# Token MLP products as three float32r products of rounded high parts and remainders

## The diff under test

Each operand of the two MLP products is split into a high part, rounded to float32r, and a remainder (also float32r). A product becomes three: high by high, high by remainder, remainder by high, summed in PSUM. In the down product the high and low weights lie side by side, so that one product of 512 columns and one of 256 do the three. The weights are split once in the set-up. ScalarE computes GELU twice from PSUM, once rounded and once into a float32 ring of four, and VectorE subtracts the two. The normalised values overwrite their input, the steps on VectorE and GpSimd are cut finer and come in another order, and the PSUM banks of the down product become a ring of two, one sequence each. The transposed feed-forward weights are stored to memory in the set-up and loaded again at the start of attention.

```diff
--- before.py
+++ after.py
@@ -106,6 +106,8 @@
         residual = nc.dram_tensor("residual", [B, T, D], F32, kind="Internal").ap()
         mixed = nc.dram_tensor("mixed", [B, T, D], F32, kind="Internal").ap()
         attended = nc.dram_tensor("attended", [B, T, D], F32, kind="Internal").ap()
+        kept_gu = nc.dram_tensor("kept_gu", [P, HALVES, 2 * FF], F32, kind="Internal").ap()
+        kept_dn = nc.dram_tensor("kept_dn", [P, FFT_, D], F32, kind="Internal").ap()
 
 
         ident = sb("ident", [P, P])
...
         ONE_DOWN = 1.0 - 2.0 ** -23
 
 
+
+        mlp_stack = ExitStack()
+        mb = sb_in(mlp_stack)
+        w1h = mb("w1h", [P, HALVES, HID], F32R)
+        w1l = mb("w1l", [P, HALVES, HID], F32R)
+        w2hl = mb("w2hl", [P, HIDT, 2, D], F32R)
 
         spec_stack = ExitStack()
         spectrum = spec_stack.enter_context(nc.sbuf_tensor("spectrum", [P, HALVES, MC, B], F32))
...
@@ -234,6 +244,11 @@
                 sp.dma_start(rope_sin[:, :], c["rope_sin"]).then_inc(loaded_tables, 16)
                 sp.wait_ge(loaded_tables, 16 * TABLES)
                 sp.wait_ge(loaded_embed, 16 * EMBED)
+                sp.wait_ge(w_evacuated, TILES)
+                sp.wait_ge(pads_set, 1)
+                sp.dma_start(kept_gu, w_gu_t[:, :, :]).then_inc(w_kept, 16)
+                sp.dma_start(kept_dn, w_dn_t[:, :, :]).then_inc(w_kept, 16)
+                sp.wait_ge(w_kept, 32)
 
             @block.scalar
             def _(act):
...
@@ -266,12 +281,16 @@
                 act.wait_ge(setup_chain, 21)
                 nc.scalar.activation(phase_cs[:, D:2 * D], reduced[:, :], ACT.Sin)
                 nc.scalar.activation(phase_cs[:, 0:D], folded[:, :], ACT.Sin).then_inc(act_chain, 1)
+                act.wait_ge(loaded_mlp, 32)
+                nc.scalar.copy(w1h[:, :, :], w1[:, :, :]).then_inc(mlp_high, 1)
+                nc.scalar.copy(w2hl[:, :, 0, :], w2[:, :, :]).then_inc(mlp_high, 1)
                 act.wait_ge(loaded_weights, 16 * WEIGHTS)
 
...
@@ -369,9 +388,14 @@
                 v.tensor_copy(small[:, 0:1], small[:, 1:2]).then_inc(quantised, 1)
                 quantise(rows_dn[:, :, :].rearrange("p h f -> p (h f)"), NDN)
                 v.tensor_copy(small[:, 0:1], small[:, 1:2]).then_inc(quantised, 1)
+                dve.wait_ge(pads_set, 1)
                 for n, (dst, src) in enumerate(moves()):
                     dve.wait_ge(w_transposed, n + 1)
                     v.tensor_copy(dst, src).then_inc(w_evacuated, 1)
+                dve.wait_ge(mlp_high, 2)
+                dve.wait_ge(loaded_mlp, 32)
+                v.tensor_tensor(w1l[:, :, :], w1[:, :, :], w1h[:, :, :].bitcast(F32), ALU.subtract)
+                v.tensor_tensor(w2hl[:, :, 1, :], w2[:, :, :], w2hl[:, :, 0, :].bitcast(F32), ALU.subtract)
 
             @block.tensor
...
@@ -573,27 +597,30 @@
             stats = one("stats", [P, SEQS, 6])
             mv1 = one("mv1", [P, SEQS, 2])
             rs1 = one("rs1", [P, SEQS])
-            y1 = one("y1", [P, SEQS, D])
             xb = two("xb", [P, SEQS, D])
-            x1t = two("x1t", [P, HALVES, SEQS * P])
-            hid = one("hid", [P, HIDT, SEQS * P])
+            x1th = one("x1th", [P, HALVES, SEQS * P], F32R)
+            x1tl = one("x1tl", [P, HALVES, SEQS * P], F32R)
+            RG = 4
+            gel = [tb(f"gel{n}", [P, SEQS * P]) for n in range(RG)]
+            hidh = one("hidh", [P, HIDT, SEQS * P], F32R)
+            hidl = one("hidl", [P, HIDT, SEQS * P], F32R)
             x2 = one("x2", [P, SEQS, D])
             stats2 = one("stats2", [P, SEQS, 6])
             mv2 = one("mv2", [P, SEQS, 2])
             rs2 = one("rs2", [P, SEQS])
-            y2 = one("y2", [P, SEQS, D])
...
@@ -632,10 +659,10 @@
 
                 def scale1(i, s):
                     pool.wait_ge(tm_n1, i + 1)
-                    nc.gpsimd.tensor_tensor(y1[:, :, :], y1[:, :, :], bcast_seq(ln1_g), ALU.mult).then_inc(tm_g1, 1)
+                    nc.gpsimd.tensor_tensor(x1[:, :, :], x1[:, :, :], bcast_seq(ln1_g), ALU.mult).then_inc(tm_g1, 1)
                     pool.wait_ge(tm_g1, i + 1)
-                    after(pool, tm_x2, i - 1)
-                    nc.gpsimd.tensor_tensor(xb[s][:, :, :], y1[:, :, :], bcast_seq(ln1_b), ALU.add).then_inc(tm_xb, 1)
+                    after(pool, tm_x2, SEQS * (i - 1))
+                    nc.gpsimd.tensor_tensor(xb[s][:, :, :], x1[:, :, :], bcast_seq(ln1_b), ALU.add).then_inc(tm_xb, 1)
 
                 def bias2(i, s):
                     pool.wait_ge(tm_xb, 2 * i + 1)
@@ -650,12 +677,12 @@
 
                 def scale2(i, s):
                     pool.wait_ge(tm_n2, i + 1)
-                    nc.gpsimd.tensor_tensor(y2[:, :, :], y2[:, :, :], bcast_seq(ln2_g), ALU.mult).then_inc(tm_g2, 1)
+                    nc.gpsimd.tensor_tensor(x2[:, :, :], x2[:, :, :], bcast_seq(ln2_g), ALU.mult).then_inc(tm_g2, 1)
                     pool.wait_ge(tm_g2, i + 1)
                     after(pool, tm_stored[s], (i - s) * 8)
-                    nc.gpsimd.tensor_tensor(h_out[s][:, :, :], y2[:, :, :], bcast_seq(ln2_b), ALU.add).then_inc(tm_out, 1)
-
-                run_steps(pool, N, [(1, norm1), (1, scale1), (0, pick), (1, bias2), (2, norm2), (2, scale2)], LAG)
+                    nc.gpsimd.tensor_tensor(h_out[s][:, :, :], x2[:, :, :], bcast_seq(ln2_b), ALU.add).then_inc(tm_out, 1)
+
+                run_steps(pool, N, [(3, norm2), (1, norm1), (1, scale1), (3, scale2), (0, pick), (1, bias2)], LAG)
 
             @block.scalar
             def _(act):
@@ -666,16 +693,18 @@
                         nc.scalar.copy(modes_t[:, k, :], ps_a[k][:, 0:HALVES * P]).then_inc(tm_modes_t, 1)
 
                 def gelu(i, s):
-                    after(act, tm_down, i)
+                    after(act, tm_down, SEQS * i)
                     for m in range(HIDT):
                         act.wait_ge(tm_up, HIDT * i + m + 1)
-                        nc.scalar.activation(hid[:, m, :], ps_h[m % 2][:, :], ACT.Gelu, bias=b1[:, m:m + 1]).then_inc(tm_gelu, 1)
+                        nc.scalar.activation(hidh[:, m, :], ps_h[m % 2][:, :], ACT.Gelu, bias=b1[:, m:m + 1]).then_inc(tm_high, 1)
+                        after(act, tm_low, HIDT * i + m + 1 - RG)
+                        nc.scalar.activation(gel[m % RG][:, :], ps_h[m % 2][:, :], ACT.Gelu, bias=b1[:, m:m + 1]).then_inc(tm_gelu, 1)
 
                 def take_x(i, s):
+                    after(act, tm_up, HIDT * i)
                     for k in range(HALVES):
                         act.wait_ge(tm_xt, HALVES * i + k + 1)
-                        after(act, tm_up, HIDT * (i - 1))
-                        nc.scalar.copy(x1t[s][:, k, :], ps_a[k][:, :]).then_inc(tm_x1t, 1)
+                        nc.scalar.copy(x1th[:, k, :], ps_a[k][:, :]).then_inc(tm_x1h, 1)
 
                 run_steps(act, N, [(1, take_modes), (2, gelu), (1, take_x)], LAG)
 
@@ -683,7 +712,8 @@
             def _(pe):
                 def inverse(i, s):
                     pe.wait_ge(tm_modes, i + 1)
-                    after(pe, tm_x1t, HALVES * i)
+                    after(pe, tm_x1h, HALVES * i)
+                    after(pe, tm_x1l, HALVES * i)
                     for k in range(2):
                         for h in range(HALVES):
                             last = nc.tensor.transpose(ps_a[k][:, h * P:(h + 1) * P],
@@ -698,12 +728,16 @@
                     last.then_inc(tm_inv, 1)
 
                 def up(i, s):
-                    pe.wait_ge(tm_x1t, HALVES * (i + 1))
+                    pe.wait_ge(tm_x1h, HALVES * (i + 1))
+                    pe.wait_ge(tm_x1l, HALVES * (i + 1))
                     for m in range(HIDT):
                         after(pe, tm_gelu, HIDT * i + m - 1)
+                        cols = slice(m * P, (m + 1) * P)
                         for k in range(HALVES):
-                            last = nc.tensor.matmul(ps_h[m % 2][:, :], w1[:, k, m * P:(m + 1) * P], x1t[s][:, k, :],
-                                                    start=(k == 0), stop=(k == HALVES - 1))
+                            nc.tensor.matmul(ps_h[m % 2][:, :], w1h[:, k, cols], x1th[:, k, :], start=(k == 0), stop=False)
+                            nc.tensor.matmul(ps_h[m % 2][:, :], w1h[:, k, cols], x1tl[:, k, :], start=False, stop=False)
+                            last = nc.tensor.matmul(ps_h[m % 2][:, :], w1l[:, k, cols], x1th[:, k, :],
+                                                    start=False, stop=(k == HALVES - 1))
                         last.then_inc(tm_up, 1)
 
                 def turn_x(i, s):
@@ -715,20 +749,24 @@
                         last.then_inc(tm_xt, 1)
 
                 def down(i, s):
-                    pe.wait_ge(tm_gelu, HIDT * (i + 1))
-                    after(pe, tm_x2, i)
                     for b in range(SEQS):
+                        after(pe, tm_x2, SEQS * i + b - 1)
                         for m in range(HIDT):
```

(100 more changed lines are left out.)

## What the kernel has to compute

```python
x = layernorm(x, ln1_g, ln1_b)
h = jax.nn.gelu(x @ mlp_w1 + mlp_b1, approximate=False)   # 256 -> 1024
x = x + h @ mlp_w2 + mlp_b2                               # 1024 -> 256
x = layernorm(x, ln2_g, ln2_b)
```

## Baseline

| what | value |
|---|---|
| measured, three runs | 4630.23, 4631.98, 4635.59 us |
| median | 4631.98 us |
| span of the profiled execution | 4631.8 us |
| TensorE busy | 4260.3 us, 92% |
| VectorE busy | 3008.6 us, 65% |
| ScalarE busy | 1659.3 us, 36% |
| GpSimd busy | 1727.6 us, 37% |
| MLP stage, 545 to 1670 us: TensorE, VectorE, ScalarE, GpSimd busy | 1018.16, 270.47, 233.64, 476.71 us |
| granted clock of TensorE in that stretch | 0.95 |

### Its profile

How to read it: one execution, slowest core, us unless ns; L and a number is a source line. 1 busy time by engine, 2 the same in 40 slices (tenths; PEclk the granted TensorE clock), 3 DMA queues, 4 the chain that set the end, 5 groups by cost and what they waited for, 6 DMA issues and landing times. The chain is left out here.

```text
span 4631.8 us, 76537 instructions
## 1 busy us (share of the span) xinstructions
PE 4260.3 (92%) x21284; PEld 3168.7 (68%) x21412; DVE 3008.6 (65%) x6361; ACT 1659.3 (36%) x3089; POOL 1727.6 (37%) x2010
## 2 busy tenths in 40 slices
PE   2998799899899969999999999999998999999999
PEld 1665665665566548888888888888885666666666
DVE  4443422222222237888888887887877999999998
ACT  0221122112212224444444444444443444444444
POOL 5440144434434433333333333333333344444433
PEclk8555899999999989999999999999998999999999
DMA  2221101000100000010000010000001111111111
GB/s 76 63 61 49 28 28 36 27 27 28 35 27 27 27 20 28 27 30 27 27 30 28 27 31 27 27 31 27 27 26 36 44 46 46 45 46 44 47 44 41
DMA packets 190667, 164.72 MB, mean 36 GB/s; under 512 B 36241, under 2 KB 187794, under 8 KB 190610
## 3 DMA queue, kind: packets, MB, share of 16 engines
q1 hardware_dynamic: 181138, 153.83, 11.0%
q0 software_dynamic: 4096, 4.20, 0.5%
q10 hardware_dynamic: 5376, 5.97, 0.4%
HBM read 96.82 MB, written 67.11 MB: 35 GB/s over the span
## 5 line engine op out<-in xcount | busy, mean ns | idle before, releaser
L1326 PE MATMUL ps_gu<-w_gu,ff_xqt 128*128 128x352 f32 x2048 | 640.4, 466 | 0.9 <-ACT ff_xqt L1285 0.9
L1326 PEld LDWEIGHTS ps_gu<-w_gu,ff_xqt 128*128 128x128 f32 x2048 | 380.2, 191 | 203.2 <-issue 2.2
L1060 PEld LDWEIGHTS ps_o<-at_v_aug,at_probs 128*128 128x128 f32 x4096 | 501.7, 193 | 8.2 <-issue 1.7
L914 POOL TENSOR_SCALAR_AFFINE_SELECT at_probs<-at_probs 128x2048 f32<-128x2048 f32 x128 | 256.9, 2007 | 651.0 <-ACT at_probs L973 651.0
L1060 PE MATMUL ps_o<-at_v_aug,at_probs 128*128 128x17 f32 x4096 | 487.3, 256 | 1.1 <-DVE at_h_new L1116 1.1
L762 DVE TENSOR_TENSOR x<-ps_y,xb 128x1024 f32<-128x1024 f32 x32 | 39.2, 1225 | 687.9 <-PE ps_y L722 687.9
L722 PE MATMUL ps_y<-w,hid 128*128 128x256 f32 x2048 | 474.6, 395 | 0.8 <-ACT hid L672 0.8
L989 PE MATMUL ps_tr<-ident,at_stack 128*128 128x128 f32 x3072 | 430.2, 276 | 34.6 <-ACT at_qt L927 31.9
L705 PE MATMUL ps_h<-x1t,w 128*128 128x512 f32 x1024 | 449.5, 597 | 0.0
L722 PEld LDWEIGHTS ps_y<-w,hid 128*128 128x128 f32 x2048 | 407.5, 201 | 61.1 <-ACT hid L672 1.6
L989 PEld LDWEIGHTS ps_tr<-ident,at_stack 128*128 128x128 f32 x3072 | 353.5, 144 | 78.8 <-ACT at_qt L927 55.0
(11 more groups left out here) (198 smaller groups left out, 7840.3 us busy)
## 6 DMA issues: line engine op xcount, KB each, us to landing
residual<-emb SPq DMA_DIRECT2D x128, 128.0 KB, 1.7
res_in<-residual SPq DMA_DIRECT2D x32, 512.0 KB, 4.2
mixed<-h_out SPq DMA_DIRECT2D x32, 512.0 KB, 3.2
at_h_in<-mixed SPq DMA_DIRECT2D x128, 128.0 KB, 2.0
at_h_again<-mixed SPq DMA_DIRECT2D x128, 128.0 KB, 2.2
attended<-at_h_new SPq DMA_DIRECT2D x128, 128.0 KB, 2.1
ff_h_in<-attended SPq DMA_DIRECT2D x128, 128.0 KB, 2.0
ff_h_again<-attended SPq DMA_DIRECT2D x128, 128.0 KB, 2.1
```

The lines of the kernel that those rows point to most:

```text
L914: nc.gpsimd.affine_select(out=probs[s][:, :, :], in_=probs[s][:, :, :], compare_op=ALU.is_ge, fill=0.0, base=0, pattern=[[0, N_HEAD], [1, ...
L1060: last = nc.tensor.matmul(outs[:, h, :], probs[s][:, h, :], v_aug[s][:, h, :], start=True, stop=True)
L1326: last = nc.tensor.matmul(ps_gu[:, n, 0:HALF], xqt[s][:, k, :], w_gu[:, k, n * HALF:(n + 1) * HALF], start=(k == 0), stop=(k == HALVES - 1))
```

## Forecast, written ahead of the run

A ring of down product, norms and transposes was taken to bound the MLP turn: 14 plus 1.2 plus 10.3 to 12, say 26.5 us, saving 226 us over 31 turns; with 10 us for set-up and reload, 4418 us (4375 to 4475).

## Timing with the edit

New time over old: 1.0032, so close to no change.

The changed kernel takes 4649.48 us (median of 20 runs, 4623.65 to 4669.63) against 4633.59 us (median of 20, 4628.04 to 4637.05) in the same series: a ratio of 1.0032, with a 95% interval of 1.0023 to 1.0042. It is slower by 0.3%, where 4418 us was forecast. Its runs also lie 46 us apart, those of the kernel before 9 us.

What follows compares the result with a forecast made beforehand.

Steps and rivals of the forecast that it cites:

- the gain that was forecast: Whole kernel: 226 us saved over 31 MLP turns, 10 us put on set-up and reload, ending at 4418 us.
- the remainders on VectorE fit into its idle time: MLP stage: VectorE's added remainder operations, 13 more, were claimed to fit into its idle time.
- The count of 13 more operations: MLP stage: the number of operations VectorE's remainders were said to add.
- the down product takes 10.3 to 12 us: MLP turn: down product in float32r, from 14 us to 10.3 to 12 us.
- the sum: MLP turn: 14 us from down's end to transposes, plus 1.2, plus 10.3 to 12 of down, say 26.5 us.
- one float32r product of 512 columns takes about 0.21 us: MLP products on TensorE: about 0.21 us for 512 columns, some 0.11 to 0.16 us for 256.
- The feared way to a slower kernel: MLP products: two passes, 0.43 us per 512 columns; up and down 20.5 us each, turn 45, about 4980 us; slower 0.03.
- the up product, paced by the doubled GELU, takes 12 us: MLP turn: up needs about 10.2 us of TensorE, but 16 GELU operations of 687 ns pace it to 12.
- the norms, from the down product's end to the transposes, fall from 19 to 14 us: MLP turn: moving the second norm's normalise and scaling behind the first's takes off 1.4 and 4.7 us, leaving some 14.
- a turn takes 26.5 us: MLP stage: a turn of four sequences falls from 33.8 to say 26.5 us, 7.3 us less.
- The mechanism of the gain: MLP turn: cheaper float32r products and reordered norms shorten both TensorE's work and the ring of down product, norms and transposes.
- the set-up and the reload of the weights cost ten microseconds: Set-up stores and splits, mostly beside the gathers, together with the weight reload: 10 us.

Runs made afterwards that it cites:

- run 670: Not a label: "that run" followed by 670 ns. The run: changed kernel with the remainder subtraction's first operand from PSUM; 4401.32 us, ratio 0.9503 to the kernel before.

## Looking back

### Why the prediction was wrong

The main cause: the eight subtractions per turn that make the hidden tile's remainder read both operands from SBUF while GpSimd applies gains and biases there, and the two engines wait for each other. In the changed kernel one subtraction takes 1.41 us in the mean, at best 0.66. With only its first operand taken from PSUM (a left-over tile of the same size) and all other work kept, it takes 0.68 us, and the kernel falls from 4649 to 4401 us. With the subtractions untouched and the second norm's gain and bias and the down product's bias left out on GpSimd but for one column each, it takes 4443 us. So about 248 us were lost to that one collision, more than the gain that was forecast (4632 to 4418 us). The changed kernel's own trace says the same: in 24 turns the last six subtractions took 11.0 to 11.1 us and the turn 37.1 to 37.7; in five turns VectorE went ahead, the six took 3.7 us, a gain on GpSimd waited instead, and the turn was 30.6 to 32.1.

Point by point:

- That the remainders on VectorE fit into its idle time: this step failed. The idle time was counted, 270 of 1125 us busy in the MLP stage before, but not what ran on GpSimd in it. In one turn of the changed kernel (its down product from 1034.68 us on) the last six subtractions took 11.08 us and ended 1.2 us after GpSimd's work; with the PSUM operand, 3.66 us. The count of 13 more operations was off too: there are 17 a turn, ten subtractions and seven sums, but the run with the PSUM operand keeps them all and is fast.
- That the down product takes 10.3 to 12 us: it took 21.4 us in that turn, since its first sequence consumes the eight remainders as they come; with the PSUM operand it took 12.1 us (1013.17 to 1025.23 in that run's trace). A pair here is the two products that do the three of one hidden tile. Of the 9.3 us between, 7.8 are in the first eight pairs (11.47 against 3.65 us) and 1.5 in the 24 behind them, of which the first ran at a lower clock.
- The clock was not in the sum. TensorE's granted clock was 0.88 over 895 us of the MLP stage with the collision, 0.95 before the change and 0.99 with the PSUM operand. In that same turn it first waited for remainders, and from 1040 to 1049.5 us it was granted 0.50, its lower level of 1.2 GHz (0.64 us for a pair against 0.35). With the PSUM operand the float32r products are all still there and the clock is 0.99, so the lower clock followed from the waiting and not from the products.
- That one float32r product of 512 columns takes about 0.21 us: nearly right, 0.23 us, and 0.12 for 256 columns; three, 0.70 us, cost less than one float32 product before, 0.88. The feared way to a slower kernel, two passes for each float32r product and 4980 us, did not happen.
- That the up product, paced by the doubled GELU, takes 12 us: right, 12.2 in that turn (1020.57 to 1032.73).
- That the norms, from the down product's end to the transposes, fall from 19 to 14 us: nearly right, 15.2. The second norm's normalise, which now stands ahead of the remainders, was itself stretched, four operations in 5.51 us instead of 1.4.
- That a turn takes 26.5 us: it was 35.6 us in the mean, 27.3 with the PSUM operand, and the 4401 us of that run lie inside the range of 4375 to 4475 that was given. The mechanism of the gain was right, and a mechanism of loss was missing.
- That the set-up and the reload of the weights cost ten microseconds: about right in the sum. The MLP stage started 2.7 us later and attention took 7.4 us longer. The embedding had started 5.3 us later, 4.1 of them again a GpSimd copy held by two subtractions of VectorE. Where the 7.4 us come from was not separated; with the PSUM operand and the same reload attention took 1820.4 us, only 2.0 more than before the change.

The Trainium skill states the rule, in "SBUF — State Buffer", section "SBUF: two separate sides": VectorE and GpSimd share a port pair that is locked, not divided: whoever starts first has it for the whole instruction, and a VectorE operation with two SBUF inputs contends for it with a GpSimd operation that reads SBUF. The trace agrees: a subtraction takes from 0.66 to 2.88 us, which is its own time and up to 2.2 us more, about one GpSimd operation of 2.4 us.

Moving the collision does not cure it. With the second norm's normalise placed behind all remainders the kernel took 4612 us: the remainders then ran beside the first norm's gain on GpSimd, which grew from 2.77 to 4.40 us and holds up the transposes. VectorE also waited 150 us in all for the second norm's scaling, which the new order puts later; the two were not separated.

What stays open: in the run with the PSUM operand that operand was a left-over tile, so 4401 us shows the price of the collision; a version that computes the remainder itself from PSUM was not run. In that run the normalising operations were still held (858 ns in the mean), and what that costs was not measured. How the 248 us divide between waiting and the lower clock is known for the one turn only.

### What to carry to other kernels

Before idle time on VectorE is spent, look at what GpSimd does in that same stretch: a VectorE operation whose operands all lie in SBUF cannot be costed by its duration alone (here the normalising went from 409 to 1376 ns, the subtraction from 677 to 1414), and the timeline of both engines side by side shows it. If one of two tensor operands can be read from PSUM, the operation keeps its own duration: 677 ns with the left-over tile, and in that run 670 to 692 ns for all 64 remainders of the up product's input, which read PSUM by design (one pair of them at 1016.18 us, beside GpSimd's bias). When an order is changed to avoid such a collision, ask which operation stands there instead, and whether that one is on the chain.

### What was not expected of the hardware

An operation of VectorE with one tensor operand and two per-row scalars, all in SBUF (the normalising), was held by GpSimd in the same way, 409 against 1376 ns, while subtractions with one operand in PSUM were not (677 ns with GpSimd at work beside them). The wait is mutual: GpSimd's one-column copy of 0.19 us took 4.30 us beside two subtractions of VectorE, and a gain of 2.35 us took 5.79 where VectorE's six subtractions went ahead of it. And this kernel is less steady: 46 us between its fastest and slowest of 20 runs, against 9 us for 20 runs of the kernel before. Its turns are of two kinds some 6 us apart, so by an estimate seven or eight turns of the other kind would make the 46 us; with a trace of one run alone, that is not shown.
